# A new timetable for the side work of a recurrence, with the FFN bias moved into GELU's bias pointer

## The edit

The timetable is rewritten. `place` takes the next free step of an engine for each operation, in place of fixed residues modulo 7. A weight chunk gets 30 steps (CP) in place of about 20, so the FFN begins later (FS is computed), and an FFN chunk gets 13 steps (G) in place of 14; product 1 of a chunk is issued 16 steps ahead of its use in place of 12. The add of b1 on VectorE goes, and GELU gets b1 as its bias. The bias rows of the two projections, f32 with one partition before, are split into three bf16 rows at the start (three copies are loaded, and VectorE subtracts the bf16 part once or twice), and `ones` becomes bf16.

```diff
-FS = 672
-PS = 28
+G = 13
+PS = 24
+CP = 30
+DVE_FREE = [True] * T
+ACT_FREE = [True] * T
+
+def place(free, start, n, every=1):
+    out = []
+    t = start
+    while len(out) < n:
+        if free[t]:
+            free[t] = False
+            out.append(t)
+            t += every
+        else:
+            t += 1
+    return out
...
+for _b in range(1, 5):
+    for _v in range(4):
+        for _p, _t in enumerate(place(ACT_FREE, bx_step(_b, _v) + 16, 4)):
+            BXE_STEP[_b, 4 * _v + _p] = _t
+for _n in range(16 * HC):
+    SIGN_STEP[_n] = place(ACT_FREE, PS + CP * (_n // 16) + CP * (_n % 16) // 16, 1)[0]
...
+FS = ALV_STEPS[4] + 19
+FS += -FS % G
 def f1_step(g):
-    return FS + 14 * g - 12
+    return FS + G * g - 16
 def p_base(h):
-    return FS + 14 * 24 + 224 * h
+    return FS + 24 * G + 16 * G * h
...
+        ZM_AT[FS + G * _g + 6 * _f] = (_g, _f)
+        GL_AT[FS + G * _g + 6 * _f + 3] = (_g, _f)
...
@@ start, VectorE
+            for r in range(2):
+                vector.tensor_scalar(out=mrow[r], in0=io_c[:, 0:1], scalar1=r + 1, scalar2=-1.0,
+                                     op0=ALU.is_ge, op1=ALU.mult).then_inc(s_mr, 1)
+            for r in range(2):
+                vector.scalar_tensor_tensor(out=bB_sb[0:3, :], in0=bB_hi[0:3, :], scalar=mrow[r][0:3, :],
+                                            in1=bB_sb[0:3, :], op0=ALU.mult, op1=ALU.add).then_inc(s_bB, 1)
...
@@ FFN, VectorE
-                    if r % 7 == 0:
-                        i = vector.tensor_tensor(out=cs, in0=cs, in1=al1[:, c:c + 1].to_broadcast([128, 128]),
-                                                 op=ALU.mult)
-                    else:
-                        i = vector.tensor_tensor(out=cs, in0=cs, in1=b1_sb[:, c:c + 1].to_broadcast([128, 128]),
-                                                 op=ALU.add)
+                    i = vector.tensor_tensor(out=cs, in0=cs, in1=al1[:, c:c + 1].to_broadcast([128, 128]),
+                                             op=ALU.mult)
...
@@ FFN, ScalarE
                     i = scalar.activation(out=hbuf[i_ % 2][c][:, 128 * half:128 * (half + 1)],
-                                          in_=f1_ps[g % 2][:, 128 * half:128 * (half + 1)], func=AF.Gelu)
+                                          in_=f1_ps[g % 2][:, 128 * half:128 * (half + 1)], func=AF.Gelu,
+                                          bias=b1_sb[:, c:c + 1])
...
@@ projection, TensorE
-                        tensor.matmul(out=bx_ps[ec % 2], lhsT=bB_sb[0:1, 128 * ec:128 * (ec + 1)], rhs=ones[0:1, :],
+                        tensor.matmul(out=bx_ps[ec % 2], lhsT=bB_hi[0:3, 128 * ec:128 * (ec + 1)], rhs=ones[0:3, :],
                                       start=True, stop=False)
```

More of the change, by code:

```diff
@@ L24 @@
 EPS = 1e-5
-FS = 672
-PS = 28
 NPS = 2 * NI
-def f1_step(g):
-    return FS + 14 * g - 12
-def p_base(h):
-    return FS + 14 * 24 + 224 * h
[L40 to L63, removed]
+G = 13
[14 more added lines that the diff above has]
+    return out
 def bx_step(b, v):
     return (90 if b == 1 else 256 * (b - 1) + 52) + 42 * v
[L70 to L80, removed]
+BXE_STEP = {}
+for _j, _t in enumerate(place(ACT_FREE, 6, 8, 5)):
+    BXE_STEP[0, _j] = _t
+for _b in range(1, 5):
+    for _v in range(4):
+        for _p, _t in enumerate(place(ACT_FREE, bx_step(_b, _v) + 16, 4)):
+            BXE_STEP[_b, 4 * _v + _p] = _t
+SIGN_STEP = {}
+for _n in range(16 * HC):
+    SIGN_STEP[_n] = place(ACT_FREE, PS + CP * (_n // 16) + CP * (_n % 16) // 16, 1)[0]
 LN_TILES = [("s", _k) for _k in range(4)]
@@ L97, with place_ln @@
 LN_STEP = {}
-for _n in range(2, NLN):
-    if _n < 4:
-        _win = [t for t in range(LN_BASE[_n], LN_BASE[_n] + 46) if t % 7 not in (0, 3)]
-    else:
[L102 to L106, removed]
+def place_ln(n):
+    st = place(DVE_FREE, LN_BASE[n], 9)
+    nm = place(DVE_FREE, st[8] + 5, 8)
+    ev = place(DVE_FREE, nm[7] + 12, 4)
+    for i, t in list(enumerate(st)) + list(enumerate(nm, 11)) + list(enumerate(ev, 23)):
+        LN_AT[t] = (n, i)
+        LN_STEP[n, i] = t
@@ new lines, with f1_step @@
+NPREP = 17
+for _n in range(2, NPREP):
+    place_ln(_n)
+ABS_STEP = {}
+for _c in range(HC):
+    _s = max(SIGN_STEP[16 * _c + 15] + 2, ABS_STEP[8 * _c - 1] + 1 if _c else 0)
+    for _p, _t in enumerate(place(DVE_FREE, _s, 8, 2)):
+        ABS_STEP[8 * _c + _p] = _t
+AL_STEP = {_c: ABS_STEP[8 * _c + 7] + 2 for _c in range(HC)}
+ALV_STEPS = place(DVE_FREE, AL_STEP[HC - 1] + 24, 5)
+FS = ALV_STEPS[4] + 19
+FS += -FS % G
+assert LN_STEP[NPREP - 1, 26] < FS
+def f1_step(g):
+    return FS + G * g - 16
@@ new lines, in p_base, with f2_step @@
+def p_base(h):
+    return FS + 24 * G + 16 * G * h
+def f2_step(n):
+    h, k = divmod(n, HC)
+    return p_base(h) + 4 * k
+ZM_AT, GL_AT = {}, {}
+for _g in range(NI * HC):
+    for _f in range(2):
+        ZM_AT[FS + G * _g + 6 * _f] = (_g, _f)
+        GL_AT[FS + G * _g + 6 * _f + 3] = (_g, _f)
+for _t in ZM_AT:
+    assert DVE_FREE[_t]
+    DVE_FREE[_t] = False
+for _t in GL_AT:
+    assert ACT_FREE[_t]
+    ACT_FREE[_t] = False
+for _b in range(5, NB):
+    for _v in range(4):
+        for _p, _t in enumerate(place(ACT_FREE, bx_step(_b, _v) + 16, 4)):
+            BXE_STEP[_b, 4 * _v + _p] = _t
@@ new lines @@
+for _t in range(T - 12, T - 4):
+    DVE_FREE[_t] = False
+EV = (("z1", 0), ("z2", 0), ("z1", 1), ("z2", 1), ("q", 0), ("q", 1))
+EV_STEP = {}
+TH_STEP = {}
+for _h in range(NPS):
+    _s = p_base(_h) + 131
+    for _n in range(16):
+        EV_STEP[_h, _n] = _s = place(DVE_FREE, _s, 1)[0]
+    for _b in range(2):
+        _s = max(EV_STEP[_h, 8 * _b + 7] + 1, TH_STEP[_h, 0, 3] + 1 if _b else 0)
+        for _p, _t in enumerate(place(ACT_FREE, _s, 4)):
+            TH_STEP[_h, _b, _p] = _t
+    for _b in range(2):
+        _s = max(EV_STEP[_h, 15 + 4 * _b], TH_STEP[_h, _b, 3] + 2)
+        for _p, _t in enumerate(place(DVE_FREE, _s, 4)):
+            EV_STEP[_h, 16 + 4 * _b + _p] = _t
+    assert EV_STEP[_h, 23] < p_base(_h) + 16 * G - 4
@@ L108 @@
+for _n in range(NPREP, NLN):
+    place_ln(_n)
+for _n in range(2, NLN - 1):
+    assert LN_STEP[_n, 26] < LN_STEP[_n + 1, 18] and LN_STEP[_n, 18] < LN_STEP[_n + 1, 8]
+for _b in range(1, NB // 2):
+    assert LN_STEP[LN_OF["s", 2 * _b + 1], 26] < bx_step(_b, 0) + 1
 OUT_AT = {}
@@ L110 @@
 for _j in range(NJ - 1):
[L111 to L133, removed]
+    _s = HALF + 128 * (_j + 1) + 1
+    for _n in (list(range(9)) + list(range(12, 20)) + list(range(25, 33))):
+        if _n in (12, 25):
+            _s += 13
+        _s = place(DVE_FREE, _s, 1)[0]
+        OUT_AT[_s] = (_j, _n)
+        OUT_STEP[_j, _n] = _s
+    assert _s < HALF + 128 * (_j + 2)
+LN_TR = {LN_STEP[_n, 18] + 1: _n for _n in range(2, NLN)}
+LN_LD = {LN_STEP[_n, 18] + 1: _n + 2 for _n in range(2, NLN - 2)}
+XM_ST = {LN_STEP[_n, 26] + 1: _n for _n in range(2, NLN) if LN_TILES[_n][0] == "m" and LN_TILES[_n][1] % 2 == 1}
+WCM_AT = {OUT_STEP[_j, 19 if _f else 8] + 1: (_j, _f) for _j in range(NJ - 1) for _f in range(2)}
+Y_AT = {OUT_STEP[_j, 32] + 1: _j for _j in range(NJ - 1)}
+SIGN_AT = {t: n for n, t in SIGN_STEP.items()}
+ABS_AT = {t: n for n, t in ABS_STEP.items()}
+AL_AT = {t: c for c, t in AL_STEP.items()}
 ST_AT = {SIGN_STEP[16 * c + 8 * f + 7] + 1: (c, f) for c in range(HC) for f in range(2)}
-ALV_STEPS = [t for t in range(AL_STEP[HC - 1] + 13, FS) if t % 7 in (0, 1, 3, 5)][:5]
-assert ALV_STEPS[4] < FS - 10, (ALV_STEPS, FS)
-WC_AT = {1000 + 64 * dc: dc for dc in range(DC)}
+WC_AT = {1200 + 64 * dc: dc for dc in range(DC)}
 F1_AT = {f1_step(g): g for g in range(NI * HC)}
 F2_AT = {f2_step(n): n for n in range(NPS * HC)}
-XF_AT = {i: FS + 448 * (i - 1) + 8 for i in range(2, NI)}
+XF_AT = {(FS + 32 * G * (i - 1) + 2 if i >= 2 else 480 + 180 * i): i for i in range(NI)}
 W1_AT = {f1_step(g - 3) + 8: g for g in range(3, NI * HC)}
@@ L145 @@
 BX_AT = {bx_step(b, v): (b, v) for b in range(1, NB) for v in range(4)}
[L146 to L153, removed]
+BXE_AT = {t: x for x, t in BXE_STEP.items()}
+EV_AT = {t: x for x, t in EV_STEP.items()}
+TH_AT = {t: x for x, t in TH_STEP.items()}
+for _b in range(1, NB):
+    for _v in range(4):
+        _e = bx_step(_b, _v + 1) if _v < 3 else 256 * _b
+        assert BXE_STEP[_b, 4 * _v + 3] < _e
 def c_bxe(b):
@@ L215, in build_nc @@
         onesh = sb("onesh", 128)
-        ones = sb("ones", 256)
+        ones = sb("ones", 256, BF16)
         zero = sb("zero", 512, BF16)
-        bB_sb = sb("bB_sb", D)
-        bC_sb = sb("bC_sb", D)
+        bB_h = E(nc.sbuf_tensor("bB_sb", [128, D], F32))
+        bC_h = E(nc.sbuf_tensor("bC_sb", [128, D], F32))
+        bB_sb, bC_sb = bB_h.ap(), bC_h.ap()
+        bB_hi = bB_h.bitcast(BF16).ap().rearrange("p (n k) -> p n k", k=2)[:, :, 1]
+        bC_hi = bC_h.bitcast(BF16).ap().rearrange("p (n k) -> p n k", k=2)[:, :, 1]
+        mrow = [sb(f"mrow{r}", 1) for r in range(2)]
         al1 = sb("al1", HC)
@@ L272, in build_nc @@
         s_c = [sm(f"s_c{i}") for i in range(10)]
```

(87 more changed lines are left out.)

## The program it belongs to

```python
xn = layernorm(x)                              # x: 4 x 8192 x 1024, no scale or shift
# recurrent branch
Bx = einsum('bld,ed->ble', xn, W_B) + b_B
h[t] = tanh(A * h[t-1] + Bx[:, t])             # 8192 steps in order
s = einsum('lbd,ed->lbe', h, W_C) + b_C
# FFN branch; binarize(w) = mean(|w|, axis=1) * sign(w)
h2 = gelu(xn @ binarize(w1).T + b1)            # w1: 4096 x 1024
g = silu(h2 @ binarize(w2).T + b2)             # w2: 1024 x 4096
out = x + s * g
```

## The kernel as it stood

| what | value |
|---|---|
| time, median of 3 runs | 3556.91 us (3555.05 to 3558.37) |
| profiled execution | 3555.41 us, span 3553.8 us |
| VectorE / ScalarE / TensorE busy | 2960.6 / 2415.8 / 2368.9 us |
| 39 to 380 us (weight preparation) | 1407 tanh, two per step: 0.485 us per step |
| 380 to 1780 us (FFN, first half) | 6778 tanh: 0.413 us per step |
| 1900 to 3400 us (FFN, second half) | 6963 tanh: 0.431 us per step |
| bias row of the projection (TensorE, L846) | 496 matmuls, f32, 568 ns each |
| first scan of the recurrence | at 38.76 us |

### Profiler output for the unedited kernel

One profiled execution on the slowest core, in us unless ns is written; L12 is line 12 of the kernel. 1 busy time (PEld: TensorE's weight loads), 2 busy tenths in 40 slices (PEclk: granted clock), 3 DMA queues, 4 the chain that ended last, 5 costly groups with the idle time before them and its releaser, 6 DMA issues.

```text
span 3553.8 us, 68504 instructions; the slowest of 8 cores (3523.6 to 3553.8 us)
## 1 busy us (share of the span) xinstructions
PE 2368.9 (67%) x10500; PEld 1275.6 (36%) x10500; DVE 2960.6 (83%) x21589; ACT 2415.8 (68%) x18697; POOL 54.5 (2%) x147
## 2 busy tenths in 40 slices
PE   5898566666656676665666766666667666676644
PEld 3565333333333333333333333333333333333311
DVE  6677888888888988888888887888888888888877
ACT  6788666666666666666666676777677666777665
POOL 0000000000000000000000000000000000000000
PEclk7656567776776777777777777877778787877765
DMA  5556234443434444444344443434443444434322
GB/s 169 187 182 194 83 103 135 122 132 122 128 115 137 126 123 123 131 122 131 113 128 131 121 140 117 129 123 132 128 145 116 140 129 136 131 117 129 122 74 66
DMA packets 282255, 455.95 MB, mean 128 GB/s; under 512 B 31698, under 2 KB 162770, under 8 KB 277716
## 3 DMA queue, kind: packets, MB, share of 16 engines
q1 hardware_dynamic: 280660, 449.47, 41.1%
q0 software_dynamic: 1152, 2.10, 0.4%
HBM read 394.82 MB, written 58.72 MB: 128 GB/s over the span
## 4 chain that ended last, share of the span: by engine, by line
DVE 65%; ACT 18%; PE 12%; issue 4%; DMA 1%; SPq 0%; POOL 0%; DVEq 0%; ACTq 0%
DVE pk L604 22%; DVE pk L599 19%; ACT d L733 10%; ACT pk L733 6%; DVE pk L621 5%; DVE pk L629 5%; DVE xnq L462 3%; PE pk L849 3%; DVE stq L450 2%; PE pk L864 2%; PE pk L861 2%; PE pk L846 2%; DVE pk L517 1%; DVE raw L524 1%; DVE pk L537 1%
## 5 line engine op out<-in xcount | busy, mean ns | idle before, releaser
L733 ACT ACTIVATE d<-pk 128x4 f32<-128x4 f32 x8194 | 1060.5, 174 | 548.7 <-DVE pk L604 543.7
L604 DVE TENSOR_TENSOR_SCAN pk<-atab,d 128x8 f32<-128x8 f32 x8190 | 1098.3, 180 | 282.9 <-ACT d L733 279.9
L733 ACT ACTIVATE pk<-pk 128x4 f32<-128x4 f32 x8190 | 944.5, 159 | 507.7 <-DVE pk L599 507.2
L599 DVE TENSOR_TENSOR_SCAN pk<-pk,d 128x8 f32<-128x8 f32 x8192 | 1041.3, 173 | 236.6 <-ACT pk L733 195.5
L878 PE MATMUL pk<-xfT,w1r 128*128 128x256 bf16 x4096 | 716.5, 335 | 774.0 <-ACT h_odd L770 400.5
L878 PEld LDWEIGHTS pk<-xfT,w1r 128*128 128x128 bf16 x4096 | 459.6, 117 | 1071.8 <-issue 942.3
L849 PE MATMUL pk<-xsT,wb_sb 128*128 128x256 bf16 x1984 | 375.6, 354 | 0.0
L896 PE MATMUL pk<-w2r,h_odd 128*128 128x512 bf16 x1024 | 313.3, 442 | 33.2 <-DVE qb L550 20.9
L846 PE MATMUL pk<-ones,bB_sb 1*128 1x256 f32 x496 | 236.8, 568 | 140.6 <-ACT d L753 140.3
L621 DVE TENSOR_TENSOR pk<-pk,al 128x128 f32<-128x128 f32 x1024 | 290.5, 284 | 23.9 <-PE pk L878 23.9
L629 DVE TENSOR_TENSOR pk<-pk,b_sb 128x128 f32<-128x128 f32 x1024 | 290.2, 283 | 0.0
(11 more groups left out here) (72 smaller groups left out, 1716.8 us busy)
## 6 DMA issues: line engine op xcount, KB each, us to landing
w1r<-s_d SPq DMA_DIRECT2D x512, 256.0 KB, 3.3
w2r<-s_d SPq DMA_DIRECT2D x1024, 128.0 KB, 3.1
raw<-w SPq DMA_DIRECT2D x32, 1024.0 KB, 6.4
xq<-xp SPq DMA_DIRECT2D x32, 512.0 KB, 4.3
s_d<-stage SPq DMA_DIRECT2D x64, 256.0 KB, 6.8
xq<-xm SPq DMA_DIRECT2D x32, 512.0 KB, 4.3
q_d<-qb SPq DMA_DIRECT2D x64, 256.0 KB, 2.2
raw<-xm SPq DMA_DIRECT2D x32, 512.0 KB, 4.6
```

The source lines that it names most:

```text
L599: i = vector.tensor_tensor_scan(out=u_ps[w][t % 8], data0=h_ps[w][t % 8], data1=d1s, initial=0.0, op0=ALU.mult, op1=ALU.add)
L604: i = vector.tensor_tensor_scan(out=u_ps[w][t % 8], data0=(amtab if t == HALF else atab)[:, 8 * w:8 * w + 8], data1=d1s, initial=0.0, op0= ...
L733: i = scalar.activation(out=h_out, in_=u_rd[w][t % 8], func=AF.Tanh)
```

## Timing with the edit

The edit saved 2.4% of the run time.

The changed kernel takes 3470.85 us (3468.54 to 3473.56), against 3557.64 us: the ratio is 0.9757, 95% interval 0.974 to 0.9774, so 87 us or 2.4% were gained.

The account below looks back on a forecast made before the run. The prediction took the recurrence of two scans and two tanh per step as the bound, with only waits to win: 35, 8, 4 and 7 us, summing to 54, from 3556.9 to about 3503 us, range 3480 to 3532.

Parts of the forecast that it names:

- 4 us at the start: Start of the kernel: bf16 bias rows shorten it, less their added preparation on VectorE; 4 us by estimate.
- a share of 8 us in the FFN: FFN: of VectorE's 23.9 us wait for the first product, shorter bias rows and earlier issue, less 13-step chunks, win 8 us.
- 35 us of the preparation: Weight preparation: 30 steps per chunk end ScalarE's 21.9 us store wait and most of its 17.4 us projection wait; 35 us.
- they count only where they end a wait: TensorE's bias-row matmuls: shortening them wins time only where it ends a wait.
- the 15 us for the FFN and the smaller waits: 8 us in the FFN, and 7 us from smaller waits on raw loads and on the output product at the end.
- The risk that the prediction named: FFN, 13 steps per chunk: 512 chunks each wait 0.15 us, 77 us lost, ending near 3580; chance of slower 0.05.
- The b1 add: Recurrence loop: an extra VectorE operation between scan pairs costs almost nothing, 0.42 us with the add, 0.43 us without.

## Afterwards

### Why the prediction was right in direction and wrong in size

**The main cause.** The f32 bias rows, the matmuls that add the biases of the projection and the output product, held TensorE's queue; what carried the gain is the part of the change that the title leaves out. With only these rows made bf16 in the kernel before, the time fell from 3557.6 to 3485.3 us, 72 of the 87 us gained; with only these rows put back to f32 in the changed kernel, it rose to 3551.2 us. So the rest of the change is worth 14 us with bf16 rows and 6 us without them, and the direction of the forecast came out mainly by the part that it priced at a few us. With bf16 rows made as long again by matmuls of zeros, the two timetables took 3548.5 (new) and 3552.3 us (old). So it is the length of the row and not its type. The lower clock of the matmuls behind long rows has a share that no run separates; of the 275 us of TensorE's busy time that bf16 rows alone saved, 218 were in the rows themselves. A row took 1.15 us from its start to the first real matmul at TensorE's lower clock, 0.32 us as bf16; there are 248 of the projection, at 0.60 to 1.15 us each before and 0.21 to 0.32 us after, and 62 of the output product, at 1.02 to 2.00 us before and 0.31 to 0.54 us after. The Trainium skill ("FP8 and Floating Point Precision", section "TensorE Precision Notes") says that true fp32 takes four passes through the array; the traces agree in kind, with 3.6 times the time for a row of one partition against three bf16 rows.

**The step that failed: the rows were priced as side work.** The prediction gave the bf16 rows 4 us at the start and a share of 8 us in the FFN, and gave 35 us of the preparation to spreading it over more steps. The rows alone, in the old timetable, gained 72 us in all. They took the preparation's wait for stage stores from 21.9 to 6.9 us, the wait for the projection from 17.4 to 4.2 us and VectorE's wait for product 1 before the multiply by alpha from 23.9 to 0.9 us. The projection's f32 rows stood in the profile with 236.8 us busy on an engine that was 67% busy, and the prediction said that they count only where they end a wait. That is right, but it did not ask which waits lay behind them: those three did, the one for product 1 almost wholly, the one for the projection by three quarters, the one for the stores by two thirds. By stages, the 35 us forecast for the preparation became 53 us in the first 1024 steps, the 15 us for the FFN and the smaller waits became 27 to 28 us in the steps behind them, and the 4 us at the start 2.8 us on the profiled core.

**A wait named after a DMA was largely TensorE's.** ScalarE waited for "s_d<-stage", a store, and the prediction took it for a matter of how dense the stores come. With shorter TensorE rows and the same stores it fell by two thirds, to 6.9 us, and with bf16 rows made long again it was 26.5 us. The program that issues the DMAs waits for TensorE's sums of a weight chunk before it loads the next one, and the stores stand behind that wait: its waits for these sums were 200.8 us in the preparation before, and 165.8 us with the bf16 rows:

```profile
SPq L321 <- PE pk L864: 200.8, 28, 12.9
...
SPq L327 <- PE pk L888: 165.8, 28, 9.4
```

That this order is the link is argued from the program, not isolated. The sum of these waits does not decide it alone: with the weight preparation packed to 19 steps per chunk in the changed kernel it was 148.6 us, and ScalarE still waited 16.1 us for the stores.

**Spreading the preparation: right sign, half the size beside short rows.** Packed again to 19 steps per weight chunk, the changed kernel takes 3488.8 us, so the 30 steps are worth 18 us and not 35, once TensorE is relieved. The two remedies end largely the same waits: the first 1024 steps took 473 us before, 428 us with the new timetable and f32 rows, 438 us with the old timetable and bf16 rows, and 420 us with both. With f32 rows the whole new timetable is worth only 6 us (3551.2 against 3557.6 us): what it saves in the first 1024 steps it loses in the second half (1804 us against 1761), where VectorE waits 44.4 us for the output product. So the new timetable could be afforded there only with the short rows; whether its 13 steps per FFN chunk or its new places for the output product bring that wait was not isolated. The risk that the prediction named, 13 steps leaving TensorE behind where a projection and an output product meet, fits that wait with f32 rows; with the rows as changed it is 4.3 us.

**The b1 add: right.** It was said that a VectorE operation between two scan pairs costs almost nothing. Put back on VectorE with GELU's bias taken out, it gave 3466.5 us, ratio 0.9736 (0.9716 to 0.9757), against 0.9757 (0.974 to 0.9774) for the changed kernel: taking 290 us of work from VectorE gained nothing that could be measured.

**The residue that was left out.** The prediction counted 54 us and let other waits stand. The undisturbed step (the median from one step's first scan to the next), 0.407 us in the first half and 0.425 us in the second, gives 3408 us for 8192 steps; with the 38.8 us of start and 11 us behind the last scan the kernel before had some 96 us of disturbance. With bf16 rows alone some 30 us of it were left, and in the changed kernel 16 us, so most of it hung on TensorE's queue. The start was 2.8 us shorter on the profiled core, of the size of the 4 us forecast; the spread over the eight cores is 2.7 us before and 4.1 us after, so more is not to be read from it.

### What to carry to other kernels

Where in-order engines serve a recurrence, work out the undisturbed step first: the distance to it (here 96 us) is what can be won, and busy time of engines beside the loop is not. Look then at what stands in the in-order queue ahead of each late result, the small f32 matmuls too: at the lower clock a bias row of one partition took 1.15 us with 256 columns and 2.00 us with 512, and the same bias split into three bf16 rows in one matmul 0.32 and 0.54 us. A wait that the profile names after a DMA can still be that of an engine for which the issuing program waited.

### What the runs showed of the hardware

A bias as a pointer makes ScalarE's instruction longer: GELU on 128x128 takes 273 ns without and 363 ns with it. The Trainium skill ("ScalarE: Activation LUTs", section "What ACT_TABLE_LOAD costs") puts each pointer operand at about 93 ns, and the trace agrees with 90 ns. It fits in the gap of the step, as the unchanged 0.425 us shows; the kernel without it took 3466.5 us against 3470.9, which the intervals of the ratios do not tell apart.

TensorE's granted clock was lower in the kernels with long bias rows, though not in every stage. Before, and with bf16 rows in the same timetable (stretch in us, its length, busy us of TensorE and of its weight loads, VectorE, ScalarE and GpSimd with their instructions, granted clock, DMA share, GB/s):

```profile
39.00:380.00 341.00, 281.56 (x995) 178.90 (x996) 259.08 (x1920) 264.27 (x1975) 9.68 (x24) 0.58 0.52 166
1900.00:3400.00 1500.00, 1029.15 (x4635) 522.52 (x4635) 1249.89 (x8971) 1040.20 (x7798) 0.00 (x0) 0.78 0.42 129
...
39.00:380.00 341.00, 239.92 (x1044) 152.15 (x1045) 287.87 (x2137) 286.03 (x2160) 10.40 (x26) 0.69 0.57 176
1900.00:3400.00 1500.00, 919.16 (x4358) 469.73 (x4356) 1249.12 (x9042) 1030.78 (x7864) 0.00 (x0) 0.76 0.41 126
```

It is 0.58 against 0.69 from 39 to 380 us, and 0.78 against 0.76 from 1900 to 3400 us. The same eight projection matmuls take 1.89 us at the lower level (1.2 GHz) and 1.05 us at the higher (2.4 GHz). With long rows, f32 or bf16 zeros, TensorE was 66 to 67% busy at a mean clock of 0.72 to 0.74; with short rows it was 60% busy at 0.74 to 0.76.
